# Layer 1 in a two-layer decoder: expert blocks written out, split projections, and routing by pairs of tiles

## The diff under test

Three things. In `softmax_attention` the key and value projections of the next tiles are cut in halves that stand between the transposes of `turn_p`, and ScalarE's copy `turned` comes ahead of the exponentials. In `dispatch` the group is two tiles (`HT`) in place of four (`TG`), so eight rounds in place of four, with two of the four weight splits of a round placed between the picks and the places; `silu_blocks` gathers in the same eight groups. TensorE's code in `silu_blocks` is written out for all 64 pairs, and each block owner is loaded alone, inside or behind the first product of the pair before.

```diff
@@ softmax_attention, ScalarE
+                    if first and more:
+                        turned(i, h + 1)
                     for b in range(U):
                         if follows:
                             exponentials(i, t + 1, b)
-                        if b == 0 and first and more:
-                            turned(i, h + 1)
@@ softmax_attention, TensorE
-                    turn_p(i, t)
+                    turn_p(i, t, (0, 1))
                     if first and more:
                         pe.wait_ge(S["mx_act"], i * 4 + 2 * h + 3)
-                        keys(i, h + 1)
+                        keys(i, h + 1, (0,))
                     if not first and more:
-                        values(0)
+                        values(0, (0,))
+                    turn_p(i, t, (2, 3))
+                    if first and more:
+                        keys(i, h + 1, (1,))
+                    if not first and more:
+                        values(0, (1,))
                     weigh(i, t)
@@ dispatch (every TG, GT, NG of the rounds becomes HT, HT * P, NH)
+    AHEAD = 2
+    NH = NT // HT
-        Bs = [norm_buffers(sb, f"n{b}") for b in range(2)]
+        Bs = [pair_norm_buffers(sb, f"n{b}") for b in range(2)]
-            return range(g * NR // NG, (g + 1) * NR // NG)
+            return range(g * NR // NH, (g + 1) * NR // NH)
+            def low_weights(es):
+                for e in es:
+                    dve.wait_ge(M["s"]["w_hi"], e + 1)
+                    dve.tensor_tensor(M["wl"][:, e, :], stage[:, e % 3, :], M["wh"][:, e, :], ALU.subtract).then_inc(M["s"]["w_lo"], 1)
-            for g in range(NG):
+            for g in range(NH):
                 picks(g)
+                if g:
+                    low_weights(split_of(g)[:AHEAD])
                 places(g)
                 settle(g)
-                for e in split_of(g):
-                    dve.wait_ge(M["s"]["w_hi"], e + 1)
-                    dve.tensor_tensor(M["wl"][:, e, :], stage[:, e % 3, :], M["wh"][:, e, :], ALU.subtract).then_inc(M["s"]["w_lo"], 1)
+                low_weights(split_of(g)[AHEAD if g else 0:])
@@ silu_blocks
-    done = [((TOP1 * GT * (g + 1) - NR1) // P + NR1 + 1) // 2 for g in range(NG)]
+    done = [((TOP1 * HT * P * (g + 1) - NR1) // P + NR1 + 1) // 2 for g in range(NT // HT)]
@@ silu_blocks, GpSimd
-                g, t = T // TG, T % TG
-                if t == 0:
+                g, t = T // HT, T % TG
+                if T % HT == 0:
@@ silu_blocks, VectorE
-                ready = sum(m >= d + 6 for d in done) * TG * TOP1
+                ready = sum(m >= d + 6 for d in done) * HT * TOP1
@@ silu_blocks, TensorE
-            def owners(i, m):
-                return [pe.value_load(M["owner"][0:1, bass.ds((i * BP + m) * 2 + a, 1)], min_val=0, max_val=NR1 - 1) for a in range(2)]
+            es = {}
+            def owner(b):
+                if b < NB1:
+                    es[b] = pe.value_load(M["owner"][0:1, b:b + 1], min_val=0, max_val=NR1 - 1)
+            def first(m):
...
+                    if a == 0:
+                        owner(2 * m + 2)
                 op.then_inc(S["gu"], 1)
+                owner(2 * m + 3)
-            def body(i, last):
-                es = {m: owners(i, m) for m in range(2)}
-                for m in range(BP):
-                    if m + 3 < BP or not last:
-                        turn(i, m + 3)
-                    if m + 2 < BP or not last:
-                        es[m + 2] = owners(i, m + 2)
-                        first(i, m + 2, es[m + 2])
-                    second(i, m, es[m])
-                    if m + 1 < BP or not last:
-                        turn_h(i, m + 1)
+            for m in range(NP):
+                if m + 3 < NP:
+                    turn(m + 3)
+                if m + 2 < NP:
+                    first(m + 2)
+                second(m)
+                if m + 1 < NP:
+                    turn_h(m + 1)
```

More of the change, by code:

```diff
@@ L651, in turn, with project @@
                 op.then_inc(S["turn_full"], 1)
-            def project(what, src, full):
-                for c in range(KC):
+            def project(what, src, full, halves=range(KC)):
+                for c in halves:
                     for kc in range(KC):
@@ L657, in project, with keys, values @@
                                        start=(kc == 0), stop=(kc == KC - 1))
-                op.then_inc(full, 1)
-            def keys(i, h):
-                if ctx_dram is not None:
+                if KC - 1 in halves:
+                    op.then_inc(full, 1)
+            def keys(i, h, halves=range(KC)):
+                if ctx_dram is not None and 0 in halves:
                     pe.wait_ge(S["ctx_in"], i * 32 + h * 16 + 16)
-                project("wk", cT, S["k_full"])
-            def values(t):
-                for kc in range(KC):
+                project("wk", cT, S["k_full"], halves)
+            def values(t, halves=range(KC)):
+                for kc in halves:
                     op = pe.matmul(mx2[:, t], cT[:, kc, t * P:(t + 1) * P], W["wv"][:, kc, :], start=(kc == 0), stop=(kc == KC - 1))
@@ L684, in score, with turn_p @@
                 op.then_inc(S["scored"], 1)
-            def turn_p(i, t):
-                for b in range(U):
+            def turn_p(i, t, units):
+                for b in units:
                     pe.wait_ge(S["scaled"], i * UG + U * t + b + 1)
@@ L1771, in sb @@
         return ctx.enter_context(nc.sbuf_tensor(f"m1_{n}", s, d))
-    s = named_semaphores(ctx, nc, "m1", "w_hi w_lo w_in0 w_in1 w_in2 scattered0 scattered1 scattered2 scattered3")
+    s = named_semaphores(ctx, nc, "m1", "w_hi w_lo w_in0 w_in1 w_in2 " + " ".join(f"scattered{g}" for g in range(NT // HT)))
     return dict(s=s, place=sb("place", [P, NT, 8], mybir.dt.int32), pw=sb("pw", [P, NT, TOP1]), owner=sb("owner", [1, NB1], mybir.dt.int32),
@@ L1794, in experts @@
             return sb(n, [P, NR])
-        Bs = [norm_buffers(sb, f"n{b}") for b in range(2)]
-        xnT = sb("xnT", [P, KC, GT])
+        Bs = [pair_norm_buffers(sb, f"n{b}") for b in range(2)]
+        xnT = sb("xnT", [P, KC, HT * P])
         stage = sb("stage", [P, 3, 3 * C])
[L1799 to L1804, removed]
+        nm, z, rz, zs = (sb(n, [P, HT]) for n in ("nm", "z", "rz", "zs"))
+        sh, ex, pr, wt, rw = (sb(n, [P, HT, NE]) for n in ("sh", "ex", "pr", "wt", "rw"))
+        cand, mark = (sb(n, [P, HT, NE + NS]) for n in ("cand", "mark"))
+        top8, pick, p8, miss, far8 = (sb(n, [P, HT, 8]) for n in ("top8", "pick", "p8", "miss", "far8"))
+        sel = sb("sel", [P, HT, NR], BF16)
+        r, lt, k1, k2, key, k3 = (sb(n, [P, HT, NR]) for n in ("r", "lt", "k1", "k2", "key", "k3"))
         cnt, nb, last, cnt2, nb2, new, base, off, d, end, any_, e0, e1, cap = (
@@ L1808, in dispatch @@
         more = sb("more", [P, NR, NT])
-        eq = sb("eq", [P, TG, TOP, NR])
-        eq2 = sb("eq2", [P, TG, TOP, NR])
+        eq = sb("eq", [P, HT, TOP, NR])
+        eq2 = sb("eq2", [P, HT, TOP, NR])
         sofar = sb("sofar", [P, 1])
@@ L1817, in dispatch @@
         index, blocks, steps = experts("index"), sb("blocks", [P, 1]), sb("steps", [P, NT])
-        mx = [pb(f"mx{b}", [P, 512]) for b in range(2)]
-        lg = pb("lg", [P, TG, NE])
-        rank = pb("rank", [P, TG, NR])
+        mx = pb("mx", [P, 512])
+        lg = pb("lg", [P, HT, NE])
+        rank = pb("rank", [P, HT, NR])
         tot = pb("tot", [P, NR])
@@ L1825, in dispatch @@
         w_in = [M["s"][f"w_in{b}"] for b in range(3)]
-        scattered = [M["s"][f"scattered{g}"] for g in range(NG)]
+        scattered = [M["s"][f"scattered{g}"] for g in range(NH)]
         block = ctx.enter_context(nc.Block())
         def over_tiles(ap):
-            return ap.unsqueeze(1).to_broadcast([P, TG, NR])
+            return ap.unsqueeze(1).to_broadcast([P, HT, NR])
         def split_of(g):
-            return range(g * NR // NG, (g + 1) * NR // NG)
+            return range(g * NR // NH, (g + 1) * NR // NH)
         @block.sync
@@ L1846, in _ @@
             pool.iota(steps_i[:], pattern=[[P, NT]], base=0, channel_multiplier=0).then_inc(S["iotas"], 1)
-            norm_pool(pool, S, Bs[0], K, 0)
+            pair_rstd(pool, S, Bs[0], K, 0, 0)
             pool.wait_ge(K["s"]["cleared"], 16 * 2 * NG)
-            for g in range(NG):
-                if g + 1 < NG:
-                    norm_pool(pool, S, Bs[(g + 1) % 2], K, g + 1)
+            for g in range(NH):
+                if g + 1 < NH:
+                    pair_rstd(pool, S, Bs[(g + 1) % 2], K, *divmod(g + 1, 2))
                 pool.wait_ge(S["placed"], g + 1)
-                for t in range(TG):
+                for t in range(HT):
                     for c in range(TOP):
                         pool.indirect_dma_start(
-                            out=M["sent"], out_offset=bass.IndirectOffsetOnAxis(ap=M["place"][:, g * TG + t, c:c + 1], axis=0),
```

(135 more changed lines are left out.)

1 line of the change is left out of this document (removed).

## What the kernel has to compute

```python
x = x + _L1_attn_ref(_layernorm(x), ...)             # causal, 16 heads of 16
x = x + _L1_xattn_ref(_layernorm(x), ctx_1024, ctx_1024, ...)
x = x + _L1_ffn_ref(_layernorm(x), ...)

def _L1_ffn_ref(hidden_states, classifier_weight, e_score_correction_bias, gate_up_proj, down_proj):
    E_R, E_Z, K, SCALE = 32, 8, 6, 2.5
    scores = jax.nn.softmax(x @ classifier_weight.T, axis=-1)
    _, topk_idx = jax.lax.top_k(scores + e_score_correction_bias[None, :], K)
    topk_w = jnp.take_along_axis(scores, topk_idx, axis=1) * SCALE
    w_full = jnp.zeros((T, E_T)).at[jnp.arange(T)[:, None], topk_idx].add(topk_w)
    out0 = x * w_full[:, E_R:].sum(axis=-1, keepdims=True)
    routed_w = w_full[:, :E_R].T
    def body(out, xs):
        Wgu, Wd, we = xs
        gate, up = jnp.split(x @ Wgu.T, 2, axis=-1)
        return (out + we[:, None] * (jax.nn.silu(gate) * up @ Wd.T), None)
```

## The kernel as it stood

| what | value |
|---|---|
| median of 3 runs | 1684.61 us (1683.84 to 1689.31) |
| the profiled execution | 1686.63 us, span 1684.9 us |
| busy: PE, DVE, ACT, POOL | 66%, 50%, 40%, 42% |
| scatter of rows (POOL, L1855) | 96, mean 1054 ns, 0.30 us between two |
| gather of rows (POOL, L2098) | 96, mean 1012 ns, 0.30 us between two |
| expert blocks, 1340 to 1590 us: ACT `se_xh`, `se_hh`, `se_sg`, `se_yr` | 609, 390, 377, 597 ns each |
| the same, DVE `se_xl`, `se_hf`, `se_hl`, one sum into `xs` | 692, 421, 417, 484 ns each |
| stretches of time: attention before routing, routing, blocks and end | 880 to 1160, to about 1330, to 1685 us |
| granted clock in these three | 0.83, 0.50, 0.81 |

### Its profile

The page is one execution under the profiler, slowest core; times in us unless marked ns, Lnnn a source line. Parts: engine busy times, 40 slices in busy tenths (PEclk is TensorE's granted clock), DMA queues, the critical chain, the costliest instruction groups (busy, mean ns, idle before and its releaser), DMA issues. The chain is left out here.

```text
span 1684.9 us, 29453 instructions
## 1 busy us (share of the span) xinstructions
PE 1108.3 (66%) x8711; PEld 847.9 (50%) x8712; DVE 848.6 (50%) x2060; ACT 668.1 (40%) x2342; POOL 700.6 (42%) x837
## 2 busy tenths in 40 slices
PE   4785888652999999288884688751110467777650
PEld 2553666541888888156652466531110355555530
DVE  2544666551565555268864465437665122344542
ACT  1222767410444555156661576622221233333320
POOL 2774455325881000366644344314666100055244
PEclk9898999755999999789998799875555688888885
DMA  8224333003341110300004365323443233365433
GB/s 272 75 83 136 113 112 113 1 25 118 116 142 56 47 41 32 99 26 25 25 1 92 56 117 109 56 53 114 150 144 120 85 107 112 105 181 165 143 116 99
DMA packets 129741, 159.20 MB, mean 94 GB/s; under 512 B 13648, under 2 KB 106126, under 8 KB 129664
## 3 DMA queue, kind: packets, MB, share of 16 engines
q1 hardware_dynamic: 114816, 119.68, 25.0%
q0 software_dynamic: 14848, 38.59, 7.2%
HBM read 88.72 MB, written 72.88 MB: 96 GB/s over the span
## 5 line engine op out<-in xcount | busy, mean ns | idle before, releaser
L2098 POOL DMA_INDIRECT se_got<-back,m_place x96 | 97.2, 1012 | 248.0 <-DMA back<-se_yr 202.7
L1855 POOL DMA_INDIRECT sent<-rt_n_xn,m_place x96 | 101.2, 1054 | 61.1 <-DVE m_place L1930 33.1
L1059 ACT ACTIVATE ha_p<-ha_sc,ha_nm 128x128 f32<-128x128 f32 x256 | 92.0, 410 | 68.6 <-PE ha_tp L1157 49.1
L608 ACT ACTIVATE sa_p<-sa_sc,sa_nm 128x128 f32<-128x128 f32 x256 | 91.4, 394 | 64.9 <-DVE sa_nm L489 36.9
L918 POOL TENSOR_TENSOR ha_p<-ha_p,ha_rz 128x512 f32<-128x512 f32 x64 | 65.3, 1041 | 114.3 <-DVE ha_rz L953 114.3
L608 ACT ACTIVATE xa_p<-xa_sc,xa_nm 128x128 f32<-128x128 f32 x256 | 91.5, 395 | 47.4 <-PE xa_tp L692 33.4
L1643 DVE TENSOR_TENSOR gb_hb<-gb_ph,sp_b 128x512 f32<-128x512 f32 x92 | 63.6, 692 | 90.9 <-PE gb_ph L1727 89.0
L2200 PE MATMUL se_pg<-m_wh,se_xh 128*128 x256 | 80.4, 314 | 42.1 <-issue 26.7
L445 POOL DMA_INDIRECT sa_got<-back_rows,place x32 | 33.0, 1030 | 179.3 <-POOLq L32 170.5
L2190 PE MATMUL se_px<-ident,se_xr 128*128 128x128 f32 x256 | 46.3, 313 | 89.1 <-issue 45.5
L1727 PE MATMUL gb_ph<-gb_xh,sp_wh 128*128 128x256 bf16 x368 | 101.4, 276 | 0.7 <-issue 0.7
(11 more groups left out here) (397 smaller groups left out, 3449.2 us busy)
## 6 DMA issues: line engine op xcount, KB each, us to landing
sent<-sp_zero SPq DMA_DIRECT2D x8, 2048.0 KB, 7.9
se_xr<-sent SPq DMA_DIRECT2D x64, 256.0 KB, 2.9
back<-se_yr SPq DMA_DIRECT2D x64, 256.0 KB, 3.2
rt_stage<-in_L_ffn_w SPq DMA_DIRECT2D x32, 384.0 KB, 4.3
sp_stage<-in_L_ffn_w SPq DMA_DIRECT2D x32, 256.0 KB, 2.6
sp_stage<-in_L_ffn_w POOLq DMA_DIRECT2D x32, 256.0 KB, 3.0
sent_rows<-sp_zero SPq DMA_DIRECT2D x1, 5888.0 KB, 19.2
gb_xr<-sent_rows SPq DMA_DIRECT2D x23, 256.0 KB, 2.8
```

Source lines behind the costliest of these rows:

```text
L608: op = act.activation(p[:, b, j, :], sc[b][:, j, :], ACT.Exp, bias=nm[:, b, j:j + 1], accum_out=z[:, b, j:j + 1])
L1059: op = act.activation(p[:, b, j, :], sc[b][:, j, :], ACT.Exp, bias=nm[:, b, j:j + 1], accum_out=z[:, b, j:j + 1])
L1855: pool.indirect_dma_start(out=M["sent"], out_offset=bass.IndirectOffsetOnAxis(ap=M["place"][:, g * TG + t, c:c + 1], axis=0), in_=Bs[g % 2 ...
L2098: pool.indirect_dma_start(out=got[:, t, c, :], out_offset=None, in_=M["back"][0:2 * done[g] * P, :], in_offset=bass.IndirectOffsetOnAxis(a ...
```

## Timing with the edit

Run time went down by 5.8%.

The changed kernel took 1589.52 us (median of 4 runs, 1585.5 to 1590.08), the kernel before 1685.36 us on the same chip: a ratio of 0.9423, 95% interval 0.94 to 0.9445, some 96 us less. The profiled execution took 1590.08 us, with a span of 1588.4 us.

The account below looks back on a forecast made before the run. It took often-stalled TensorE to lead the expert blocks and VectorE's chain to set routing; 1685 - 95 + 14 - 16 - 3 = 1585 us, with some contention 1590 us, range 1562 to 1628.

Parts of the forecast that it names:

- The blocks: Last layer's expert blocks: 3.3 us a pair instead of 4.8, 64 x 1.5 = 95 us less.
- some 7 us to a turn: TensorE's loop over expert blocks: one turn costs about 7 us of 19, and 15 turns are removed.
- strongest way to the other side: Written-out code fetched as it runs: TensorE stays at 4.8 us a pair, 1689 us in all; slower given 0.03.
- Single owner loads hidden behind half a product: Expert blocks: owner loads taken singly should hide most of their time, seen before as a 0.65 us gap.
- The 3.3 us a pair: Expert blocks: 2.6 us of TensorE matmuls plus some waiting on ScalarE and VectorE gives 3.3 us a pair.
- Routing: Placing by two tiles: scan, block count and links paid eight times, 178 us in place of 159; about 14 us lost.
- how much later the last placing comes: Routing: the last placing comes some 32 us later, though the first comes 5 us sooner.
- about 22 us for each pair of tiles: Routing on VectorE: a pair of tiles takes about 22 us, against 40 us per group of four before.
- The shorter last group of scatters: End of routing: last scatter half as long, 12 x 1.3 = 16 us less.
- The end: Behind the last stored block: 12 gathers follow, not 24, 16 us less.
- Attention: Attention stages: split projections and the earlier copy are worth about 3 us.
- Contention in the denser blocks: Expert blocks: some contention lifts the summed 1585 us to the stated 1590 us.

## Looking back

### Why the prediction was right, and where its terms missed

The prediction was 1590 us; 1589.52 us was measured. The forecast of a large gain in the expert blocks held. That the total came within 1 us is luck: the terms for the routing and for the attention were each wrong by 11 us and cancelled, the 4 us that the blocks fell short were made up by 5 us of contention that did not come, and one of the reasons for the blocks is refuted.

**The blocks: 95 us less predicted, 90.7 us measured.** The sum went by what was seen at a turn of the loop, 2.89 and 1.17 us of idle time and matmuls at 0.42 us behind them, so its size held whatever caused it. It called these waits nearly all "issue", though 12.6 of the 35.2 us ahead of the first product stood against VectorE's `se_hf`, and it put some 7 us to a turn, where the part that went with the stalls measured 4.6 us. The main cause of the measured outcome is four loads of block owners into TensorE's registers, which the top of each loop turn repeated although the turn before had read the same values. In the changed kernel TensorE's blocks were put back into the loop of four pairs, with the owner loads in twos ahead of each first product, and only those four loads were left out (the second products of a turn's first two pairs then took the weights of two fixed experts). The blocks took 237.5 us, against 311.5 us with the four loads: 74.0 of the 90.7 us, or 4.6 us for each of the 16 times that they ran. That kernel took 1609.1 us where the kernel before took 1689.0 us. The grouping of routing and gathers has no part in it: written out but with both by four tiles again, the blocks took 221.7 us. The four loads have two transposes in front of them, of 0.4 us together, and TensorE then idled for 2.9 us. The matmuls behind ran slowly: in the 7.7 us behind one such stall the granted clock was 0.56, most of it at the lower of its two levels (1.2 GHz), and 1.00 (2.4 GHz) after that. By the Trainium skill, "TensorE: Matmul & The Clock Gate", in "What's actually happening", the throttled state is the default and activity releases it. Here the trace agrees: 2.8 us without a matmul went ahead of the 0.56, and the clock came back to 1.00 while TensorE worked. Whether the four loads cost so much by their number or by their addresses, which the loop counts in a register, no run tells apart. The other 16.7 us went with the loop and the loads in twos that it kept.

**The jump and the fetching of code: not it.** The prediction's strongest way to the other side was that written-out code would be fetched too slowly. It was not: a pair took 3.3 us written out, and 2.7 us with the owner loads taken out as well. Nor did the jump cost anything to speak of: with two owners read once ahead of the blocks and no load inside them, the blocks took 188.0 us in the loop of four pairs and 185.4 us written out, 0.17 us a turn. I had believed in the jump until that run.

**Single owner loads hidden behind half a product: refuted.** Written out, with the loads in twos as before, the kernel took 1589.84 us, and the blocks 220.5 us against 220.8. Reading two owners once for all blocks, so that each block gets the weights of one of two experts, gave 1556.18 us and blocks of 185.4 us: the loads still cost 0.55 us a pair. The 3.3 us a pair was predicted with the loads mostly hidden and ScalarE and VectorE in the way; measured, it is 2.7 us of work and these loads.

**Routing: 14 us lost predicted, 24.6 us measured.** The mechanism was right: the scan and the links are paid eight times, and VectorE's chain sets the round. The mis-sized term is how much later the last placing comes, 32 us predicted and 40.3 us measured (27.5 + 6 x 22.8 = 164.3 us from first to last placing, 119.2 us before, less 4.8 us at the start). The prediction had about 22 us for each pair of tiles. The first round alone was some 5 us longer, 2.79 us of it a wait for the fourth weight, as all four splits of that round stand behind its placing. The shorter last group of scatters gave 15.7 us, near the 16 predicted. The prediction's own terms come to 16 us (32 less 16), where it said 14.

**The end: 16 us less predicted, 15.7 us measured.** Half the gathers are left behind the last block. The 24.6 us lost in the routing are more than that: with routing and gathers by four tiles again, the routing took 184.2 us and the end 53.9 us, 8 us less together than by pairs. That is from a kernel in which the copy of the attention came late as well; routing by four tiles alone was not timed, but by these stretches going by pairs does not pay here.

**Attention: 3 us less predicted, 14.2 us measured.** The term was a guess with no row behind it. Two attention stages, the cross-attention of layer 0 and the self-attention of layer 1, each gain 7 us, about 1 us for each pair of tiles. In the first, TensorE's waits ahead of the transposes of the weights fell from 15.3 to 7.3 us, as the half projections now fill them. The halves need the early copy: with the halves kept and the copy late, the two stages took 142.1 and 165.6 us, slower than before (138.1 and 160.8), and with both 130.9 and 153.8 us. The half keys need a bank that ScalarE's copy empties, and waited 12.2 us for it in each of the two stages when the copy came behind the first exponentials. The early copy with undivided projections was not run, so how much of the gain it brings alone is not shown.

**Contention in the denser blocks: 5 us predicted, none seen.** Even without any owner load in the blocks TensorE ran pairs at 2.7 us, with the DMA engines 80% busy from 1340 to 1500 us, and waited only for VectorE, some 9 us in all.

### What to carry to other kernels

A stall that the profile calls "issue" ahead of a loop's first matmul is not proof that the jump is dear: list all that TensorE's own sequencer does there, register loads first, and carry such values from one turn to the next rather than read them again. Loads that leave TensorE idle for long are paid twice here, once as 2.9 us of idle time and once as a slower clock behind it. And before a piece of work is moved into a gap, look at which buffer it needs and who empties it: here the half projections lost time until the copy ahead of them had moved as well.

### What the runs showed of the hardware that I had not expected

Loads of block owners into TensorE registers hold up TensorE. Four of them, at addresses counted in a register, left it idle for 2.9 us behind two transposes. From the start of those transposes to the next work 3.3 us passed, so by an estimate that shares them out evenly a load took 0.8 us. In the pairs without the four loads 1.25 us passed from the start of the transposes to the first product, with two loads between: 0.6 us each by the same estimate. Written out, two loads cost 0.55 us a pair of blocks, together or one by one.

Fifteen turns of a loop of about a hundred matmuls each, with no load inside, cost 2.6 us in all. The Trainium skill, "Advanced Engine Details and Errata", section "Control Flow Timing", gives about 108 ns for a compare-and-branch. The 0.17 us a turn measured here is of that size.

A stall of 2.9 us cost 4.6 us of time. Behind it the granted clock was 0.56 for 7.7 us in the stretch measured, while gaps of 0.3 to 1.4 us in nearly every pair, without the long one, left it at 1.00.

Not tried: four owner loads added to the written-out code, which would tell apart their number from their counted addresses.
